# Attention scores and value sums taken from raw keys, with 1/std applied at the row maximum and at the copies of the turned probabilities

## The diff under test

The host hands in the keys twice, by rows and turned (keys along the columns), so that nothing is normalised or turned on the chip. VectorE copies the turned raw keys to fp32r and GpSimd makes the low part. The key's mean is removed by centred queries, and the key's weight and bias are folded into the queries (`weigh_queries`, `centre_queries`). The key's 1/std multiplies the scores in the instruction that takes the maximum, from a row spread over all partitions (`r_all`, written by VectorE's turn, a store to HBM and a broadcast load), and multiplies the turned probabilities in ScalarE's copies. The value product has the raw keys stationary and 256 turned probability columns moving; its result is turned, and one more product with a 128x128 matrix (`make_o`) brings it back with the value's weight and mean. The final sum moves to GpSimd. The loop is written out over 19 iterations, three of them after the last scores.

```diff
-def normalise(c, g):
-    p = c.parity
-    if g == 0:
-        pool.wait_ge(combined, c.upto(6, 6))
-        if c.known and c.n < 2:
-            stand_alone()
-    if not (c.known and c.n < 2):
-        pool.wait_ge(pv_done, c.shift(-2).upto(QT * NG, NG + g + 1))
-        stand_alone()
-    for t in group_tiles(g):
-        r = rows_repeated(t)
-        last = nc.gpsimd.tensor_scalar(norm[p][0:r, t, :], raw[p][0:r, t, :], neg_mean[p][0:r, t:t + 1],
-                                       rstd[p][0:r, t:t + 1], ALU.add, ALU.mult)
-    last.then_inc(norm_done, 1)
...
+def low_keys(n, part):
+    pool.wait_ge(k_high, n * 2 + part + 1)
+    if n >= 2:
+        pool.wait_ge(scores_done, (n - 1) * QT)
+    lo, hi = PARTS[part]
+    nc.gpsimd.tensor_tensor(k_lo[n % 2][:, lo:hi], raw_t[n % 2][:, lo:hi], k_hi[n % 2][:, lo:hi].bitcast(f32),
+                            ALU.subtract).then_inc(k_done, 1)
...
+def final(n):
+    pool.wait_ge(gated_done, n + 1)
+    if n >= 2:
+        pool.wait_ge(stored[n % 2], 16 * (turn(n, 2) - 1))
+    nc.gpsimd.tensor_tensor(result[n % 2][:, :, :], gated[:, :, :], x1[n % 2][:, :, :], ALU.add).then_inc(
+        result_done, 1)
...
-def transpose_keys(c, g):
-    pe.wait_ge(norm_done, c.upto(NG, g + 1))
-    if g == 0 and not (c.known and c.n == 0):
-        pe.wait_ge(max_done, c.shift(-1).upto(QT, QT))
-    if g == NG - 1:
-        pe.wait_ge(q_evac, c.upto(1, 1))
-    for j, tile in enumerate(group_tiles(g)):
-        r = rows_repeated(tile)
-        last = nc.tensor.transpose(s_ps[:, g * BANK + j * P:g * BANK + j * P + r], norm[c.parity][0:r, tile, :],
-                                   ident[0:r, 0:r])
-    last.then_inc(k_transposed, 1)
...
-def transpose_probs(c, t, g):
-    if g == 0:
-        pe.wait_ge(exp_done, c.upto(QT, t + 1))
-    if not (c.known and c.n == 0 and t == 0 and g < 2):
-        pe.wait_ge(p_evac, c.upto(QT * NG, t * NG + g - 1))
-    bank = t_ps[g % 2]
-    for j, tile in enumerate(group_tiles(g)):
-        r = rows(tile)
-        last = nc.tensor.transpose(bank[0:r, j * P:(j + 1) * P], probs[t][:, tile * P:tile * P + r],
-                                   ident[:, :])
-    last.then_inc(p_transposed, 1)
+def transpose_probs(n, j):
+    turned = n * PAIRS + j
+    if j == 0:
+        pe.wait_ge(exp_done, QT * (n + 1))
+    if turned >= 2:
+        pe.wait_ge(p_evac, turned - 1)
+    if n == 0 and j < 2:
+        pe.wait_ge(r_first, 4)
+    bank = t_ps[turned % 2]
+    for i, tile in enumerate(tiles_of(j)):
+        r = rows(tile)
+        for t in range(QT):
+            last = nc.tensor.transpose(bank[0:r, i * SQ + t * P:i * SQ + (t + 1) * P],
+                                       probs[t][n % 2][:, tile * P:tile * P + r], ident)
+    last.then_inc(p_transposed, 1)
...
-def pv(c, t, g):
-    if g == 0 and not (c.known and c.n == 0 and t == 0):
-        pe.wait_ge(u_done, c.upto(QT, t))
-    pe.wait_ge(p_evac, c.upto(QT * NG, t * NG + g + 1))
-    for j, tile in enumerate(group_tiles(g)):
-        r = rows(tile)
-        last = nc.tensor.matmul(u_ps[:, 0:D], pt[g][0:r, j * P:(j + 1) * P], norm[c.parity][0:r, tile, :],
-                                start=(tile == 0), stop=(tile == KT - 1))
-    last.then_inc(pv_done, 1)
+def pv(n, j):
+    if j == 0 and n:
+        pe.wait_ge(u_evac, n)
+    if j == 0 and n == 0:
+        pe.wait_ge(r_first, 4)
+    pe.wait_ge(p_evac, n * PAIRS + j + 1)
+    for i, tile in enumerate(tiles_of(j)):
+        r = rows(tile)
+        last = nc.tensor.matmul(u_ps[:, 0:SQ], raw[n % RAWS][0:r, tile, :], pt[j][0:r, i, :],
+                                start=(tile == 0), stop=(tile == KT - 1))
+    last.then_inc(pv_done, 1)
...
+def make_o(n):
+    pe.wait_ge(u_evac, n + 1)
+    if n == 0:
+        pe.wait_ge(late_consts, 1)
+        pe.wait_ge(r_first, 4)
+    else:
+        pe.wait_ge(gate_done, n)
+    for t in range(QT):
+        last = nc.tensor.matmul(o_ps[:, t * P:(t + 1) * P], u_t[:, t * P:(t + 1) * P], m_mat[:, :],
+                                start=True, stop=True)
+    last.then_inc(o_made, 1)
...
-def copy_probs(c, t, g):
-    act.wait_ge(p_transposed, c.upto(QT * NG, t * NG + g + 1))
-    if not (c.known and c.n == 0 and t == 0):
-        act.wait_ge(pv_done, c.upto(QT * NG, (t - 1) * NG + g + 1))
-    tiles = group_tiles(g)
-    r, n = rows(tiles[-1]), len(tiles) * P
-    bank = t_ps[g % 2]
-    nc.scalar.activation(pt[g][0:r, 0:n], bank[0:r, 0:n], ACT.Copy).then_inc(p_evac, 1)
+def copy_probs(n, j):
+    act.wait_ge(p_transposed, n * PAIRS + j + 1)
+    if n:
+        act.wait_ge(pv_done, (n - 1) * PAIRS + j + 1)
+    bank = t_ps[(n * PAIRS + j) % 2]
+    for i, tile in enumerate(tiles_of(j)):
+        r = rows(tile)
+        last = nc.scalar.activation(pt[j][0:r, i, :], bank[0:r, i * SQ:(i + 1) * SQ], ACT.Copy,
+                                    scale=rstd[n % RSTDS][0:r, tile:tile + 1])
+    last.then_inc(p_evac, 1)
...
-def high_keys(c, g):
-    act.wait_ge(k_transposed, c.upto(NG, g + 1))
-    lo, hi = group_columns(g)
-    nc.scalar.activation(k_hi[c.parity][:, lo:hi], s_ps[:, g * BANK:g * BANK + hi - lo], ACT.Copy,
-                         scale=column(W2)).then_inc(k_high, 1)
...
-def low_keys(c, g):
-    dve.wait_ge(k_high, c.upto(NG, g + 1))
-    lo, hi = group_columns(g)
-    nc.vector.scalar_tensor_tensor(k_lo[c.parity][:, lo:hi], s_ps[:, g * BANK:g * BANK + hi - lo], column(W2),
-                                   k_hi[c.parity][:, lo:hi].bitcast(f32), ALU.mult,
-                                   ALU.subtract).then_inc(k_done, 1)
...
+def weigh_queries(n):
+    held = (n - 1) % RSTDS
+    if n == 0:
+        dve.wait_ge(q_consts, 2)
+    dve.wait_ge(combined, n + 1)
+    for t in range(QT):
+        nc.vector.scalar_tensor_tensor(t_nat[:, t, :], xq[n % XQS][:, t, :], neg_mean[held][:, t:t + 1],
+                                       w_row[:, :], ALU.add, ALU.mult, accum_out=t_sum[:, t:t + 1])
+    for t in range(QT):
+        last = nc.vector.scalar_tensor_tensor(g_nat[:, t, :], xq[n % XQS][:, t, :], neg_mean[held][:, t:t + 1],
+                                              c_row[:, :], ALU.add, ALU.mult, accum_out=g_sum[:, t:t + 1])
+    last.then_inc(q_weighted, 1)
+def centre_queries(n):
+    r = rstd[(n - 1) % RSTDS][:, KT:NS]
+    dve.wait_ge(q_weighted, n + 1)
+    nc.vector.scalar_tensor_tensor(centre[:, :], t_sum[:, :], -1.0 / D, r, ALU.mult, ALU.mult)
+    if n >= 2:
+        dve.wait_ge(shift_done, QT * (n - 1))
+    for t in range(QT):
+        last = nc.vector.tensor_scalar(qb2[n % 2][:, t:t + 1], g_sum[:, t:t + 1], r[:, t:t + 1], column(QCONST),
+                                       ALU.mult, ALU.add)
+    last.then_inc(q_moments, 1)
+    dve.wait_ge(q_moments, n + 1)
+    if n:
+        dve.wait_ge(z_transposed, n)
+    for t in range(QT):
+        last = nc.vector.tensor_scalar(q_nat[:, t, :], t_nat[:, t, :], rstd[(n - 1) % RSTDS][:, KT + t:KT + t + 1],
+                                       centre[:, t:t + 1], ALU.mult, ALU.add)
+    last.then_inc(q_centred, 1)
...
+def high_keys(n, part):
+    dve.wait_ge(raw_t_in[n % 2][part], 16 * turn(n, 2))
+    if n >= 2:
+        dve.wait_ge(scores_done, QT * (n - 1))
+    lo, hi = PARTS[part]
+    nc.vector.tensor_scalar(k_hi[n % 2][:, lo:hi], raw_t[n % 2][:, lo:hi], 1.0, None, ALU.mult).then_inc(k_high, 1)
+def turn_rstd(n):
+    dve.wait_ge(combined, n + 2)
+    if n >= 3:
+        dve.wait_ge(r_out[n % 2], 16 * QUADS * (turn(n, 2) - 1 - (1 - n % 2)))
+    nc.vector.transpose(rstd_t[n % 2][:, :], rstd[n % RSTDS][:, :]).then_inc(rstd_turned, 1)
...
-def maximum(c, t):
-    dve.wait_ge(scores_done, c.upto(QT, t + 1))
-    if not (c.known and c.n == 0):
-        dve.wait_ge(exp_done, c.shift(-1).upto(QT, t + 1))
-    windows = s_ps[:, :].rearrange("p (w c) -> p w c", w=NW)[:, :, 0:WINDOW]
-    q_b2 = s_ps[:, (NW - 1) * BANK + WINDOW:(NW - 1) * BANK + WINDOW + 1]
-    joined = neg_s[t][:, :].rearrange("p (w c) -> p w c", w=NW)
-    nc.vector.tensor_scalar(joined, windows, q_b2, None, ALU.add, ALU.min,
-                            accum_out=neg_max[:, t:t + 1]).then_inc(max_done, 1)
+def maximum(n, t):
+    dve.wait_ge(scores_done, QT * n + t + 1)
+    if t == 0:
+        if n == 0:
+            dve.wait_ge(r_first, 4)
+        else:
+            dve.wait_ge(r_in[n % 2], 16 * (turn(n, 2) - (1 - n % 2)))
+    if n:
+        dve.wait_ge(exp_done, QT * (n - 1) + t + 1)
+    windows = s_ps[:, :].rearrange("p (w c) -> p w c", w=NW)[:, :, 0:WINDOW]
+    spread = r_all[n % 2][:, :].rearrange("p (w c) -> p w c", w=NW)
+    joined = scaled[t][:, :].rearrange("p (w c) -> p w c", w=NW)
+    nc.vector.tensor_tensor_reduce(joined, windows, spread, 1.0, LOWEST, ALU.mult, ALU.max,
+                                   top[:, t:t + 1]).then_inc(top_done, 1)
+def shift_by_top(n, t):
+    dve.wait_ge(top_done, QT * n + t + 1)
+    q_b2 = qb2[n % 2][:, t:t + 1]
+    nc.vector.scalar_tensor_tensor(shift[:, t:t + 1], top[:, t:t + 1], q_b2, q_b2, ALU.add, ALU.subtract,
```

(338 more changed lines are left out.)

888 lines of the change are left out of this document (318 added, 570 removed).

## The program it belongs to

```python
# x: (16, 256, 128), ctx: (16, 1601, 128), all float32
q = layernorm(layernorm(x)) * ln1_w + ln1_b
k = layernorm(ctx) * ln2_w + ln2_b
v = layernorm(ctx) * ln3_w + ln3_b
probs = softmax(q @ k.T / inv_scale_factor)          # (16, 256, 1601)
x = x + tanh(g_xattn) * (layernorm(probs @ v) * ln4_w + ln4_b)
y = layernorm(x)                                      # y_prev: y one token earlier
r = sigmoid((mu_r * y + (1 - mu_r) * y_prev) @ W_r.T)
kk = square(relu((mu_k * y + (1 - mu_k) * y_prev) @ W_k.T))
out = x + tanh(g_ffn) * (r * (kk @ W_v.T))
```

## Baseline

| what | before |
|---|---|
| time, median of 3 runs | 299.68 us (299.63 to 299.87) |
| span of the profiled execution | 297.2 us |
| TensorE, products / weight loads | 278.1 us (94%) / 270.5 us (91%) |
| VectorE | 258.9 us (87%) |
| GpSimd | 224.6 us (76%) |
| ScalarE | 188.7 us (64%) |
| DMA | 20.08 MB, mean 68 GB/s |

### One profiled run, no edit

One profiled execution on the slowest core, in us unless ns is written; L12 is line 12 of the kernel. 1 busy time (PEld: TensorE's weight loads), 2 busy tenths in 40 slices (PEclk: granted clock), 3 DMA queues, 4 the chain that ended last, 5 costly groups with the idle time before them and its releaser, 6 DMA issues.

```text
span 297.2 us, 7934 instructions
## 1 busy us (share of the span) xinstructions
PE 278.1 (94%) x2159; PEld 270.5 (91%) x2159; DVE 258.9 (87%) x828; ACT 188.7 (64%) x373; POOL 224.6 (76%) x464
## 2 busy tenths in 40 slices
PE   0678999999999999999999999999999999999995
PEld 0577999999999999999999999999999999999884
DVE  2887799999999999999999999999999998786852
ACT  1125767686676768686766767676866767676621
POOL 1558887978979797988889797989889797942330
PEclk9999999999999999999999999999999999999999
DMA  5650504031232314041332314040322300010000
GB/s 161 155 150 0 149 18 132 3 107 58 74 93 71 93 18 146 0 119 45 73 91 71 93 57 107 0 136 28 88 75 71 93 18 20 2 35 2 18 19 19
DMA packets 21471, 20.08 MB, mean 68 GB/s; under 512 B 2960, under 2 KB 17232, under 8 KB 21456
## 3 DMA queue, kind: packets, MB, share of 16 engines
q1 hardware_dynamic: 16384, 17.80, 21.6%
q10 hardware_dynamic: 5072, 2.10, 2.5%
HBM read 17.80 MB, written 2.10 MB: 67 GB/s over the span
## 4 chain that ended last, share of the span: by engine, by line
PE 49%; POOL 25%; issue 12%; DVE 10%; POOLq 1%; ACT 1%; SPq 0%; DVEq 0%
PE u_ps L497 16%; POOL norm L375 12%; PE t_ps L485 8%; POOL rstd L349 6%; PE s_ps L472 5%; PE s_ps L470 5%; PE s_ps L471 5%; PE s_ps L512 4%; DVE neg_s L868 2%; PE m_ps L537 2%; POOL rstd L357 2%; PE m_ps L541 1%; DVE k_lo L855 1%; POOL xb L388 1%; DVE x L924 1%
## 5 line engine op out<-in xcount | busy, mean ns | idle before, releaser
L375 POOL TENSOR_SCALAR norm<-raw,neg_mean,rstd 128x128 f32<-128x128 f32 (+1 forms) x200 | 105.7, 544 | 4.7 <-POOL rstd L349 4.1
L497 PE MATMUL u_ps<-norm,pt 128*128 128x128 f32 (+1 forms) x832 | 108.4, 276 | 0.0
L497 PEld LDWEIGHTS u_ps<-norm,pt 128*128 128x128 f32 (+1 forms) x832 | 100.3, 192 | 0.1
L653 ACT ACTIVATE pt<-t_ps 128x512 f32<-128x512 f32 (+1 forms) x128 | 64.2, 519 | 45.7 <-PE t_ps L485 44.7
L868 DVE TENSOR_SCALAR_CACHE_REDUCE neg_s<-s_ps 128x1604 f32<-128x1604 f32 x32 | 60.6, 1893 | 16.0 <-PE s_ps L472 15.9
L485 PE MATMUL t_ps<-ident,probs 128*128 128x128 f32 (+1 forms) x416 | 63.6, 273 | 0.5 <-ACT pt L653 0.5
L662 ACT ACTIVATE probs<-neg_s,neg_max 128x1601 f32<-128x1601 f32 x32 | 52.2, 1630 | 5.4 <-DVE neg_s L868 4.6
L789 DVE BATCH_NORM_STATS2 stats<-raw 128x6 f32<-128x128 f32 (+1 forms) x208 | 48.9, 277 | 5.3 <-DMA raw<-in_ctx 5.2
L485 PEld LDWEIGHTS t_ps<-ident,probs 128*128 128x128 f32 (+1 forms) x416 | 49.3, 141 | 2.1 <-ACT pt L653 1.0
L470 PE MATMUL s_ps<-k_hi,q_hi 128*128 128x402 f32 x128 | 47.1, 368 | 1.4 <-DVE neg_s L868 1.0
L472 PE MATMUL s_ps<-k_hi,q_lo 128*128 128x402 f32 x128 | 44.2, 345 | 0.0
(11 more groups left out here) (84 smaller groups left out, 353.4 us busy)
## 6 DMA issues: line engine op xcount, KB each, us to landing
raw<-in_ctx SPq DMA_DIRECT2D x15, 512.0 KB, 3.6
raw<-in_ctx SPq DMA_DIRECT2D x18, 256.0 KB, 3.5
xq<-in_x SPq DMA_DIRECT2D x16, 128.0 KB, 3.0
xres<-in_x SPq DMA_DIRECT2D x16, 128.0 KB, 2.7
out_x<-result ACTq DMA_DIRECT2D x16, 128.0 KB, 3.1
raw<-in_ctx SPq DMA_DIRECT2D x16, 32.5 KB
raw<-in_ctx SPq DMA_DIRECT2D x16, 1.5 KB
w_raw<-in_L_ffn_W_r SPq DMA_DIRECT2D x1, 64.0 KB, 3.7
```

The source lines that it names most:

```text
L375: last = nc.gpsimd.tensor_scalar(norm[p][0:r, t, :], raw[p][0:r, t, :], neg_mean[p][0:r, t:t + 1], rstd[p][0:r, t:t + 1], ALU.add, ALU.mult)
L497: last = nc.tensor.matmul(u_ps[:, 0:D], pt[g][0:r, j * P:(j + 1) * P], norm[c.parity][0:r, tile, :], start=(tile == 0), stop=(tile == KT - 1))
L653: nc.scalar.activation(pt[g][0:r, 0:n], bank[0:r, 0:n], ACT.Copy).then_inc(p_evac, 1)
```

## Measured

Change in run time: +19.2%.

The kernel with the change takes 357.51 us (357.06 to 357.61, four runs) beside 299.77 us (299.63 to 300.02) for the kernel before on the same chip. The ratio is 1.1923, with a 95% interval of 1.1906 to 1.1939: about 58 us slower. The profiled execution has a span of 355.3 us, beside 297.2 us before.

A forecast was written before the change was run, and what follows sets the result against it. TensorE bounded the old kernel, with VectorE the nearer limit after the change. From 299.7 us, 7 off for the batches and 3 added at the ends gave about 296 us, range 283 to 313.

The forecast's parts named there:

- the ends: Before the first maximum 0 to 3 us later, last batch's extra iteration 1 to 4 us: together about 3 us more.
- VectorE's sum: VectorE per batch: roughly 15.6 us, less 2.1 low keys and 2.6 normalising, weighing, final sum, plus 4.2: 15.9 to 16.1 with waits.
- the new waits: VectorE's steps wait for their own predecessors more often, perhaps 0.8 us a batch.
- The way named for a slower time: Key copies at one nanosecond a column, VectorE's waits not filled: batch 17.0 us, time 312 us; slower overall given 0.41.
- TensorE's part: Stationary values halve instructions, not time; turning 13 key tiles goes (about 1.4 us), `make_o` adds 0.4: about 15.4 us a batch.
- the nearer limit: With TensorE alone needing about 15.4 us a batch, VectorE bounds the batch instead, at 15.9 to 16.1 us.
- The gain of 6 to 7 us: Near 0.4 us less a batch, from 16.4 us before, over 16 batches.

## Afterwards

### Why the prediction was wrong

**The main cause.** The change gives GpSimd the low keys, a subtraction of two SBUF tensors that runs about 2.0 us twice a batch. In the order written it lies beside VectorE instructions that also read two SBUF tensors, and the two engines did not run these at the same time: one waited for the whole of the other. The residual pair (`x`, the two instructions that add the attention's result to the residual) took 2.28 us instead of 0.61, and `shift`, the small step behind the second maximum, 0.75 instead of 0.22 beside GpSimd's final sum: 2.2 us a batch, on the engine that sets the batch. With the low keys and the final sum moved to other moments, and no work taken away, the kernel took 320.5 us for 357.5, and its distance to the kernel before fell from 57.7 to 21.7 us; with the low keys nearly left out instead it took 318.0. The Trainium skill says this in "SBUF — State Buffer", section "SBUF: two separate sides": VectorE and GpSimd share a pair of ports that is an exclusive lock for the whole instruction, and VectorE needs it when it has two SBUF inputs (against a GpSimd instruction that reads SBUF) or runs in a 2-port mode. The trace agrees: the residual pair, begun 0.13 us after a low-key piece, ended 0.41 us after it. About 36 of the 58 us are this hold-up and what it sets off; 18 lie at the ends (below).

**The step that failed** is VectorE's sum. It put the new waits, of VectorE's steps for their own predecessors, at "perhaps 0.8 us" and arrived at 15.9 to 16.1 us a batch from durations read while GpSimd normalised keys, without asking what GpSimd's new instructions would lie beside. The measured batch was 19.32 us: 2.2 of it held up by GpSimd according to the records (2.0 by the batches, 18.43 against 16.46), 0.9 from TensorE's lower clock after waiting for a late `y` (ten spare products there brought 18.43 us a batch and 346.9 us in all). The way named for a slower time, dear key copies and unfilled waits at 312 us, was not the one either: the instruction behind the two key copies started 0.95 us after them, where 1.0 was forecast. The hold-up was not the only miss: with it gone the kernel still took 320.5 us, above the range of 283 to 313, because the forecast gain was missing and the ends were dearer.

**What was right.** TensorE's part: half the value products with twice the columns cost the same (112.1 us in all for 108.4). It was reckoned at 15.4 us a batch; with the low keys moved it was busy 155.69 us in ten batches, 15.6 each. That VectorE would become the nearer limit was right too.

**The gain of 6 to 7 us was not there.** The forecast took 0.4 us off each batch. With the low keys moved the batch takes 16.46 us (maxima at 77.8 and 242.4 us), and 16.49 before. VectorE was busy 15.5 us of it, where the forecast's terms add up to 15.1 (15.6 less 4.7, plus 4.2), so most of the gain was lost there; no run tells which term was short. The other 0.9 us is waits, forecast at 0.8, the longest 0.58 us for the copy of the turned `y`, which stands behind an exponential on ScalarE. TensorE's saving is not used while VectorE's chain is as long as the old batch.

**The ends were mis-sized.** The stretches ahead of the first maximum and behind the last were put at 3 us more than before and are 18 more, 5.6 and 12.4; with the low keys moved 21 us still separate the two kernels, 5.4 and 12.4 at the ends and 3.6 between, all of it ahead of the fourth batch (50.7 us from the first maximum to that batch's first, 46.8 before). The traces show what fills the ends; no run tested them. At the start the first scores, from 24.14 us (18.23 before), stand on TensorE behind the turns that spread the first 1/std from 21.45 us. At the end both query tiles share their value products, so none for the last batch starts before the second exponential is over (323.54 us); the timeline of TensorE after, the first and last of them, and then of the kernel before, the end of each tile's products, the first tile's while the second is still in its exponential:

```profile
327.64 1.10 PE L387 MATMUL u_ps<-pt,raw 128*128 128x256 f32 x4
...
334.67 1.46 PE L387 MATMUL u_ps<-pt,raw 128*128 128x256 f32 x6
```

```profile
275.65 2.17 PE L497 MATMUL u_ps<-norm,pt 128*128 128x128 f32 x18
...
280.94 2.40 PE L497 MATMUL u_ps<-norm,pt 128*128 128x128 f32 x18
```

From the start of the last maximum to the last value product that is 17.0 us after and 9.8 before. Part of it is ScalarE's order: the copies of the last turned probabilities stand behind the feed-forward activations of an earlier batch, which wait for TensorE, and start 3.1 us after the exponential's end (in the kernel before 0.8, 278.48 us behind 277.65). ScalarE after:

```profile
321.92 1.62 ACT L519 ACTIVATE probs<-scaled,shift 128x1601 f32<-128x1601 f32 x1
...
326.11 0.38 ACT L547 ACTIVATE k_relu<-m_ps 128x256 f32<-128x256 f32 x1 [1.95 <-PE m_ps L434]
...
326.65 1.57 ACT L509 ACTIVATE pt<-t_ps,rstd 128x256 f32<-128x256 f32 x4
```

The other 5 us lie behind the last value product. What stands there is one more product stage (`make_o`), layer norms that are no longer split by tile, and a TensorE at half clock (0.50 from 343.2 to 355.0 us) around an idle time of 4.70 us, where the kernel before ran spare products at full clock; their shares were not measured.

### What to carry to other kernels

Before work moves to GpSimd, list which VectorE instructions will run beside it: two SBUF inputs on VectorE next to a long GpSimd instruction cost most of it here (1.67 of 2.00 us), and a copy from SBUF to SBUF waited too, while statistics, and maxima that read scores from PSUM, ran beside it at no cost here. A wait that puts GpSimd's long pieces into such a slot was worth 36 us. When an instruction's mean grows without a change of shape (0.35 us to 2.03 us in one record), look at the other engine's timeline at its end, since this wait counts as busy. And a pipeline with one more stage, or with tiles joined, can pay at its end whatever the middle gains: here 12.4 us, by the traces alone.

### What the runs showed that was not expected

The hold-up did not depend on the waiting instruction's size: `shift` handles one element a partition and waited about 0.5 us. Its record opens 0.02 us ahead of the final sum's and still closes behind it, so a record's start does not tell which of the two will wait. It works both ways: GpSimd's 15-column statistics steps took 0.40 and 0.44 us beside the token mix, and 0.21 to 0.30 us in the kernel before. A VectorE copy with one SBUF input waited as well: between the first two batches two low-key pieces ran from 32.38 to 36.40 us, and the query copy took 1.84 us there (0.25 elsewhere). TensorE's clock did not follow the length of the wait for `y` alone. Of thirteen such waits of 2.5 to 3.0 us it fell to half behind nine and stayed full behind four. Of the eight that lasted 2.73 us it fell behind four and stayed full behind four, so the same lateness became 1.2 us in some batches and nothing in others; what decided is not shown. With the low keys moved, the same waits are at most 0.73 us and the clock stays full.
